# V transposed in bf16, and the ternary weight unpacked block by block inside the attention stage before it

**Trace summary.** How to read it: one execution, slowest core, us unless ns; L and a number is a source line. 1 busy time by engine, 2 the same in 40 slices (tenths; PEclk the granted TensorE clock), 3 DMA queues, 4 the chain that set the end, 5 groups by cost and what they waited for, 6 DMA issues and landing times.

```text
span 5820.5 us, 49296 instructions; the slowest of 8 cores (5802.4 to 5820.5 us)
## 1 busy us (share of the span) xinstructions
PE 3613.7 (62%) x14770; PEld 1352.7 (23%) x14770; DVE 1898.5 (33%) x4483; ACT 1744.1 (30%) x1790; POOL 80.0 (1%) x142
## 2 busy tenths in 40 slices
PE   3376676676676703798887798465556565145454
PEld 0011111111111101333333333122222232012121
DVE  5612212223222111212222212144444444455655
ACT  2275675665665611111111111111111111011111
POOL 0000000000000010000000000000000000000000
PEclk6576766766766656999999999767676777556566
DMA  3100000000000071110011110300000000011010
GB/s 87 44 1 29 30 1 29 29 1 29 29 1 29 15 170 44 44 44 15 29 44 44 44 44 15 83 28 17 15 30 29 30 30 15 24 56 58 29 58 29
DMA packets 73457, 206.63 MB, mean 35 GB/s; under 512 B 5618, under 2 KB 9714, under 8 KB 71154
## 3 DMA queue, kind: packets, MB, share of 16 engines
q1 hardware_dynamic: 51570, 120.63, 6.4%
q0 software_dynamic: 21632, 82.85, 4.6%
HBM read 152.08 MB, written 67.11 MB: 38 GB/s over the span
## 4 chain that ended last, share of the span: by engine, by line
PE 49%; DVE 22%; ACT 14%; issue 8%; DMA 6%; DVEq 1%; ACTq 0%; SPq 0%; POOL 0%; POOLq 0%
PE pW L76 33%; PE p L76 11%; ACT p_ate L96 6%; ACT p_ato L96 5%; DVE sqb L123 3%; DVE p_xn L123 3%; PE p L86 2%; PE pW L86 2%; DVE p_ate L123 1%; DVE p_ato L123 1%; DVE p_osb L128 1%; DVE p_vtm L128 1%; DMA p_x1col<-SCR 1%; DVEq L165 1%; DMA p_wl<-w0d 1%
## 5 line engine op out<-in xcount | busy, mean ns | idle before, releaser
L76 PE MATMUL pW<-p_xn,p_kc 64*128 64x512 bf16 x2304 | 694.0, 498 | 285.4 <-ACT p_ato L96 143.6
L96 ACT ACTIVATE p_ate<-pW 128x1536 bf16<-128x1536 f32 (+2 forms) x408 | 561.3, 1376 | 594.6 <-PE pW L76 575.8
L96 ACT ACTIVATE p_ato<-pW 128x1536 bf16<-128x1536 f32 (+2 forms) x408 | 561.4, 1376 | 40.9 <-PE pW L76 6.6
L76 PE MATMUL p<-p_ate,p_vc 128*64 128x512 bf16 x1152 | 472.1, 542 | 137.5 <-DVE p_ato L123 137.5
L79 PE MATMUL p<-p_ato,p_vc 128*64 128x512 bf16 x1152 | 477.7, 541 | 10.4 <-ACT p_ato L96 9.7
L76 PE MATMUL pW<-p_xn,p_wg 128*128 128x512 bf16 x1536 | 375.0, 388 | 103.8 <-DVE p_xn L123 103.8
L123 DVE TENSOR_TENSOR p_x1c<-p_xc,p 64x512 f32<-64x512 f32 x128 | 87.8, 686 | 1063.9 <-PE p L79 1056.8
L76 PE MATMUL pW<-p_xn,p_wq 128*128 128x512 bf16 x1536 | 349.4, 392 | 103.5 <-DVE p_xn L123 103.5
L76 PE MATMUL p<-p_h,p_wd 128*128 128x512 bf16 x1536 | 341.8, 379 | 69.2 <-DVE p_xres L123 61.1
L76 PE MATMUL pW<-p_xn,p_wu 128*128 128x512 bf16 x1536 | 363.5, 379 | 0.0
L76 PEld LDWEIGHTS pW<-p_xn,p_kc 64*128 64x128 bf16 x2304 | 159.2, 105 | 798.0 <-issue 759.5
(11 more groups left out here) (126 smaller groups left out, 3787.0 us busy)
## 6 DMA issues: line engine op xcount, KB each, us to landing
p_xcol<-XIN SPq DMA_DIRECT2D x8, 2048.0 KB, 11.9
p_xc<-XIN SPq DMA_DIRECT2D x8, 2048.0 KB, 12.5
SCR<-p_x1c POOLq DMA_DIRECT2D x8, 2048.0 KB, 13.0
p_x1col<-SCR SPq DMA_DIRECT2D x8, 2048.0 KB, 10.1
p_xres<-SCR SPq DMA_DIRECT2D x64, 256.0 KB, 2.7
SCR<-p_xres POOLq DMA_DIRECT2D x64, 256.0 KB, 2.3
p_x2col<-SCR SPq DMA_DIRECT2D x8, 2048.0 KB, 8.8
SCR<-p_x2col POOLq DMA_DIRECT2D x8, 2048.0 KB, 7.5
```

Of the source, the lines that this page charges most:

```text
L76: fn = lambda e, o=out, l=lhsT, r=rhs, s1=start, s2=stop: e.matmul(o, l, r, start=s1, stop=s2)
L96: lambda e, o=out, i=in_, f=func, k=kw: e.activation(out=o, in_=i, func=f, **k), waits, inc)
```

**Starting point.**

| | before |
|---|---|
| median of 3 runs | 5818.02 us (5817.8 to 5823.08) |
| the profiled execution | 5821.99 us |
| its span, slowest core (core 6) | 5820.5 us |
| spans of the 8 cores | 5802.4 to 5820.5 us |
| busy: TensorE, VectorE, ScalarE | 62%, 33%, 30% of the span |
| mean granted TensorE clock, core 6 | 0.728 of full speed |
| chain that ended last | TensorE 49%, VectorE 22%, ScalarE 14%, issue 8%, DMA 6% |

**Reference program.**

```python
# attention: band of 256 keys, no softmax
q, k, v = split(x @ W_qkv + b_qkv, 3)                 # W_qkv 1024 x 3072
scores = einsum('bid,bjd->bij', q, k) / sqrt(C * 256) * band_mask(T, 256)
out = layer_norm(einsum('bij,bjd->bid', scores, v), ln_w, ln_b)
# ffn: ternary weight, four 2-bit codes in each int32
enc = (packed[None, :] >> [0, 2, 4, 6][:, None]) & 3
w = (enc - 1.0).reshape(1024, 1024) * weight_scale
x_dq = clip(round(x * act_scale), -128, 127) / act_scale
out = einsum('bsi,oi->bso', x_dq, w) + bias
```

**Modification.** V is stored as bf16 instead of f32, and its transposes use the bf16 identity and a bf16 view of the PSUM tile. The unpacking of the ternary weight becomes a step of its own, one block a call, and is called once at the end of each of the 8 tiles of stage 3, between the second mean and variance and the next tile's first; its buffers are allocated before stage 3's. In the step the -1 is added to the int32 codes directly, without the cast to f32. Copies out of the shared PSUM tile no longer wait for VectorE's own previous operation. Stage 4 finds the weight ready.

```diff
-        vbuf = sb("p3_v", [128, NDC * 1024], F32)
+        vbuf = sb("p3_v", [128, NDC * 1024], BF16)
...
+        Tbb = self.p7.bitcast(BF16)[:, 0:128]
...
-                    p.trans(Tb,
+                    p.trans(Tbb,
                             vbuf[:, dc * 1024 + slot * 128: dc * 1024 + (slot + 1) * 128],
-                            self.ident_f32[:],
-                            waits=[(sc, qkv_sc), (ve, tb_war)], inc=pe)
+                            self.ident_bf[:],
+                            waits=[(sc, qkv_sc), (ve, self._p7war_ve)], inc=pe)
                     p.vcopy(vtm[:, (slot * NDC + dc) * 128:(slot * NDC + dc + 1) * 128],
-                            Tb, waits=[(pe, pe.n)], inc=ve)
-                    tb_war = ve.n
+                            Tbb, waits=[(pe, pe.n)], inc=ve, chain=False)
+                    self._p7war_ve = ve.n
...
             pending_post = flush_post
+            if 4 in self.phases:
+                self._p4u_step()
...
+    def _p4u_step(self):
+        if self.p4u_ot >= NDC:
+            return
+        ot = self.p4u_ot
+        self.p4u_ot += 1
+        p, d = self.plan, self.d
+        ve, pe = self.ve, self.pe
+        buf = self.p4u_pkt[ot % 2]
+        lws = [self.lwA, self.lwB][ot % 2]
+        w = [(ve, self.p4u_wrow_done[ot - 2])] \
+            if ot - 2 in self.p4u_wrow_done else []
+        p.dma("sync", buf[:], d["pkd"][ot * 128:(ot + 1) * 128, :],
+              waits=w, inc=lws)
+        nld = lws.n
+        wr = self.p4u_wrow[ot % 2]
+        ei = self.p4u_ei
+        wrw = [(pe, self.p4u_pe_war)] if self.p4u_pe_war else []
+        for j in range(4):
+            if j == 0:
+                p.ts(ei[:], buf[:], 3, None, ALU.bitwise_and,
+                     waits=[(lws, nld)] + wrw, inc=ve)
+            else:
+                p.ts(ei[:], buf[:], 2 * j, None, ALU.logical_shift_right,
+                     inc=ve)
+                p.ts(ei[:], ei[:], 3, None, ALU.bitwise_and, inc=ve)
+            p.ts(wr[:, j:D:4], ei[:], -1.0, None, ALU.add, inc=ve)
+        wrd = ve.n
+        Tb = self.p7[:, 0:128]
+        for ic in range(NDC):
+            p.trans(Tb, wr[:, ic * 128:(ic + 1) * 128], self.ident_f32[:],
+                    waits=[(ve, wrd), (ve, self._p7war_ve)], inc=pe)
+            self.p4u_pe_war = pe.n
+            p.vcopy(self.p4u_wt[:, ic * D + ot * 128: ic * D + (ot + 1) * 128],
+                    Tb, waits=[(pe, pe.n)], inc=ve, chain=False)
+            self._p7war_ve = ve.n
+        self.p4u_wrow_done[ot] = ve.n
+        self.p4u_wt_ready = ve.n
...
     def emit_p4(self):
-        wt = sb("p4_wt", [128, NDC * D], BF16)
...
-                p.vcopy(ef[:], ei[:], inc=ve)
-                p.ts(wr[:, j:D:4], ef[:], -1.0, None, ALU.add, inc=ve)
...
+        while self.p4u_ot < NDC:
+            self._p4u_step()
+        wt = self.p4u_wt
```

More of the change, by code:

```diff
@@ L731, in emit_p3 @@
         src, dst = self.act_io(3)
+        if 4 in self.phases:
+            self._p4u_alloc()
         es3 = ExitStack()
@@ L770, in emit_p3 @@
         s3_war_sc = 0
-        tb_war = 0
+        self._p7war_ve = 0
         o_war = 0
@@ L931, in emit_p3, with _p4u_alloc @@
         return max(gd.n, 1)
+    def _p4u_alloc(self):
+        nc = self.nc
+        self.p4u_es = ExitStack()
+        self.p4u_wt = self.p4u_es.enter_context(
+            nc.sbuf_tensor("p4_wt", [128, NDC * D], BF16))
+        self.p4u_stg = ExitStack()
+        sbs = lambda n, s, t: self.p4u_stg.enter_context(nc.sbuf_tensor(n, s, t))
+        self.p4u_pkt = [sbs(f"p4_pk{i}", [128, 256], I32) for i in range(2)]
+        self.p4u_ei = sbs("p4_ei", [128, 256], I32)
+        self.p4u_wrow = [sbs(f"p4_wr{i}", [128, D], F32) for i in range(2)]
+        self.p4u_wrow_done = {}
+        self.p4u_ot = 0
+        self.p4u_pe_war = 0
+        self._p7war_ve = getattr(self, "_p7war_ve", 0)
+    def _p4u_step(self):
[35 more added lines that the diff above has]
+        self.p4u_wt_ready = ve.n
     def emit_p4(self):
@@ L940, in emit_p4 @@
         sb = lambda name, shape, dt: es4.enter_context(nc.sbuf_tensor(name, shape, dt))
-        wt = sb("p4_wt", [128, NDC * D], BF16)
[L942 to L969, removed]
-                p.vcopy(ef[:], ei[:], inc=ve)
-                p.ts(wr[:, j:D:4], ef[:], -1.0, None, ALU.add, inc=ve)
[L972 to L983, removed]
+        if not hasattr(self, "p4u_ot"):
+            self._p4u_alloc()
+        while self.p4u_ot < NDC:
+            self._p4u_step()
+        wt = self.p4u_wt
+        wt_ready = self.p4u_wt_ready
+        wt_pe = self.p4u_pe_war
+        self.p4u_stg.close()
         x3col2 = [sb(f"p4_x3col{i}", [128, T], F32) for i in range(2)]
@@ L1119, in emit_p4 @@
         es4.close()
+        self.p4u_es.close()
         return gd.n
```

**Forecast.** The prediction took two stretches, each a chain through one PSUM tile and not a full engine, to set the end. From 5818 us it took 77 (V transposes) and 15 (unpacking): 5726 us, range 5700 to 5758.

**After the run.** New time over old: 0.9849, so faster.

The kernel is faster: the ratio of its time to that of the kernel before is 0.9849, with an interval of 0.9837 to 0.9861, that is about 88 us (5823.58 x 0.0151; 81 to 95 us). The median of all 9 runs is 5736.0 us against 5823.58 us. About a third of the runs, of both kernels, had one die at a lower clock and took 5870 to 6090 us; they are left out of the ratios, and of the medians from here on. The experiments are measured against ten further runs of the kernel before. Two of these, 5848.91 and 5871.95 us, lie above the other eight (5817.24 to 5826.41) and make the experiments' ratios some 0.0013 lower and their intervals wider, so medians are given as well: 5821.5 us for those ten runs, 5732.7 us for the changed kernel.

The account below looks back on a forecast made before the run.

Parts of the forecast that it names:

- The V transposes: Stage 3, V transposes chained through one PSUM tile: each of 256 turns 0.30 us shorter on the mean, -77 us.
- One step: V copies in stage 3: dropping their long-met wait on their own engine moves nothing more, 0 us.
- The move hides nothing: Unpacking moved into stage 3, each block paid in full: removed 122, added 109, about 2 us prefetched, -15 us.
- The way to slower: Stage 3's eight projections at half clock after TensorE pauses grown some 13 us: +343 us, 6069 us; slower 0.03.

**Why the prediction was right.**

The forecast was faster by 92 us. About 88 us were measured, a ratio of 0.9849 (0.9837 to 0.9861), and the two terms of the sum came out close to where the forecast put them, 78 us for 77 and 19 for 15; the scores and projections of the attention stage took some 3 us back.

**The V transposes are the main cause, and their size was right.** The forecast took 0.30 us off each of 256 turns through one PSUM tile (from one transpose's start to the next), 77 us. Measured over 248 of them, the stretch fell from 259.4 to 183.6 us: 0.31 us a turn, 78 us for all. TensorE was never full there. It waits for the copy and the copy waits for it, so whatever is cut from either counts 256 times. With V in bf16 as the only change, the turn at 1.2 GHz fell from 1.06 to 0.81 us, and the stretch by 59.5 us. In such a turn the transpose itself fell from 0.45 to 0.27 us and VectorE's copy from 0.29 to 0.23. That is the larger part; the rest is the wait of the next paragraph.

**One step failed: that dropping the copies' wait on their own engine moves nothing.** The forecast held such a wait, long met, to be free. With the wait put back as the only change, the bf16 turn rose from 0.74 to 0.81 us and the stretch by 18.2 us, nearly a quarter of its gain. The trace shows why: each wait is an instruction of its own on VectorE, and the one for VectorE itself comes between the wait for TensorE and the copy. With it back VectorE has 256 more semaphore instructions (5792 against 5536), and at one such copy the records of the two waits start 0.07 us apart, the first of them just after the transpose's end. Whether the wait would be free if it stood ahead of the one for TensorE was not tried. The sum survived by luck: its price came from stage 4's bf16 copies, which lacked that wait already, so that 0.74 us held both effects, and the text put both down to the type. The Trainium skill ("VectorE: DVE Perf Modes", section "The DRAIN you can't avoid") found that a semaphore after each of eight VectorE copies in a row cost nothing extra; here, where the copy also waits for TensorE, the measurement differs, 0.07 us a turn. The Trainium skill ("Perfetto Trace Analysis", section "Identifying Dependency Chains") says that an instruction which waits on several engines may get a semaphore instruction ahead of it; the trace agrees, with one such instruction more for each of the 256 copies.

**The move hides nothing, as forecast, and the stretch gave 19 us where 15 were expected.** A step in stage 3 costs 12.7 us in full, since VectorE goes from it straight to the next tile's mean and variance: the gaps before seven projections grew by 89.5 us while the wait before stage 4's first load shrank by 108.7. With the unpacking put back into stage 4 and nothing else undone, the kernel was no slower (a median of 5730.1 us against 5732.7), and the trace gives the move 2.1 us. The gain is in what left the step. Four casts of 0.29 us and their gaps made 1.6 us a step, 12.8 us in all, when they were put back. The term that the forecast put at nothing is again the dropped wait: the weight's f32 turn fell from 1.06 to 0.99 us with nothing else changed in it, 64 times 0.07, or 4.5 us. Together 12.8 + 4.5 + 2.1 = 19.4 us.

**The way to slower did not come.** The forecast named projections at half clock behind the longer pauses of TensorE, +343 us. The eight projections took 348.5 us after and 348.0 before. The gaps ahead of them grew by 12.8 us each, and on core 3 the granted clock over the first 43 us of a projection was 0.94 to 0.97 of full speed before and 0.94 to 0.96 after.

**What stays open.** How much of the 18.2 us of the dropped wait the kernel keeps. With the wait put back, the scores and products behind the transposes took 357.3 us against 368.4. By the parts of stage 3 the wait's net cost is then 7.2 us and by the ratios some 7, but by the medians of whole runs 18.5; those runs overlap (5736 to 5755 us with the wait, 5728 to 5745 without), and they do not decide it.

**What to carry to other kernels.**

Where two engines hand one buffer back and forth, price the whole turn, start to start, and look for a turn of the new kind elsewhere in the same trace; but list all that differs in it, or one effect is credited with another's gain. Work that is moved into another stage is only hidden if its engine has slack there: read which engine the chain is on at the new place before counting anything. A wait that has long been met is not free when its instruction stands on a chain with hundreds of turns.

**What the runs showed of the hardware.**

A long-met wait cost VectorE 0.07 us for each operation when it came behind another wait (above).

When the own-engine wait was dropped, the stretch of V transposes got shorter and the one behind it longer. On core 3, with the wait and 25.3 us of V transposes in a tile, "scores and products" was granted 0.65 to 0.77 of full clock; without it and after 22.7 to 23.3 us, 0.64 to 0.72, and TensorE was busy 223.6 us instead of 216.0 with the same instructions. The three kernels without the wait took 366.0 to 368.4 us there, the two bf16 kernels with it 357.3 and 359.7. Length alone does not order them: the kernel before, with 32.4 us of f32 transposes a tile, had 0.64 to 0.77 and took 367.1 us there, nearly the 369.1 of the changed kernel. In one tile of the changed kernel the clock rose from 1.2 to 2.4 GHz while scores ran and was back at 1.2 GHz (granted 0.50) from the start of the products; with the wait put back it fell during the products (0.62 over the first 2 us of them). So in this tile the moment of the fall shifted. Timeline of TensorE, that tile (24 matmuls a row), of the changed kernel:
```profile
4283.34 1.85 PE L76 MATMUL pW<-p_q,p_k 128*128 128x128 bf16 x24
4288.10 2.72 PE L76 MATMUL pW<-p_sT,p_vtm 128*128 128x128 bf16 x24 [2.91 <-DVE p_sT L123]
4290.61 1.64 PE L76 MATMUL pW<-p_q,p_k 128*128 128x128 bf16 x24
4295.38 2.72 PE L76 MATMUL pW<-p_sT,p_vtm 128*128 128x128 bf16 x24 [3.12 <-DVE p_sT L123]
```
The same tile with the own-engine wait put back:
```profile
4287.16 2.38 PE L76 MATMUL pW<-p_q,p_k 128*128 128x128 bf16 x24
4291.93 2.31 PE L76 MATMUL pW<-p_sT,p_vtm 128*128 128x128 bf16 x24 [2.38 <-DVE p_sT L123]
4294.03 2.36 PE L76 MATMUL pW<-p_q,p_k 128*128 128x128 bf16 x24
4298.80 2.35 PE L76 MATMUL pW<-p_sT,p_vtm 128*128 128x128 bf16 x24 [2.40 <-DVE p_sT L123]
```
Products (`p_sT`) take 2.72 us in the first and 2.3 in the second, while scores (`p_q`) take 1.6 to 1.9 us in the first and 2.4 in the second. What sets the moment of the fall was not tried.
